# A gated cross-attention and feed-forward layer on eight cores: x in half tiles, first layer norm by single tiles, squares in two parts, two chunks interleaved

### What does this kernel compute?

```python
def fake_quant(x, scale, zp):
    return (jnp.clip(jnp.round(x / scale + zp), 0, 255) - zp) * scale

# x (2, 1024, 2048), ctx (2, 2048, 2048)
x = x + tanh(g_xattn) * matmul(fake_quant(layernorm(x), s1, z1), fake_quant(ctx, s2, z2))
n = layernorm(x)
e = norm(n, axis=-1); mask = e > 64.0          # a row's norm is at most sqrt(2048)
w = take_along_axis(lut4, idx4bit(qweight), 1) # 4 bit planes -> dense weight (2048, 2048)
y = where(mask, n @ w8.T, n @ w.T) + bias      # w8 likewise, by 8 bit planes
x = x + tanh(g_ffn) * y
```

### What was edited?

x is loaded in halves of a tile, each with a semaphore, and its statistics are taken half by half. LN1 is done for tile 0 alone, for tile 1 alone, then for tiles 2 and 3. ScalarE scales the first context piece behind the copies of tile 0. Chunk 0 of x1 is ordered by tile, each waiting for its own copies, and the row sums r are made for each pair. The squares of x1 are summed in two parts, columns 0 to 1535 and 1536 to 2047. Chunks 2 and 3 of the two pairs are interleaved on TensorE, and the transposes of unit weights and of LN2 rows stand at other places among them. Two transposes of rows go to other PSUM banks. ScalarE makes leaves from unit 9 on instead of unit 8, unit 7 is transposed ahead of the first full-width unit, and later units at other places. VectorE's selects are dealt out anew. The core of the diff:

```diff
+Q1_BANKS = (2, 3, 4, 5, 2, 5, 3, 5)
...
-FILL_AFTER = {8: 7, 10: 8, 13: 9, 16: 10, 19: 11, 22: 12, 24: 13, 26: 14, 28: 15}
-SUBTRACT_AFTER = {half + 1: m for half, m in FILL_AFTER.items() if m != UNITS - 1}
-X1_AFTER = {0: (0, 1), 2: (2, 3), 4: (4, 5), 5: (6, 7)}
+FILL_AFTER = {9: 8, 12: 9, 15: 10, 18: 11, 20: 12, 23: 13, 25: 14, 28: 15}
+SUBTRACT_AFTER = {8: 7} | {half + 1: m for half, m in FILL_AFTER.items() if m != UNITS - 1}
+SQUARES = tuple((t, part) for pair in PAIRS for part in range(2) for t in pair)
+X1_AFTER = {0: (0, 1), 2: (2, 3), 3: (4, 5), 5: (6, 7)}
...
 def act_leaves(n):
 
-    return (0, 3) if n >= 8 else (0,) if n == 0 else ()
+    return (0, 3) if n >= 9 else (0,) if n == 0 else ()
...
-            return acc_half[:, n if n < BANKS else 2 + n % 2]
+            v = Q1_BANKS[n]
+            return acc_half[:, v] if v < BANKS else tp_half[:, v - BANKS]
...
-                sp.dma_start(xs[:, t], x_v[t]).then_inc(x_in[t], 16)
+                for h in range(2):
+                    half = slice(h * UI, (h + 1) * UI)
+                    sp.dma_start(xs[:, t, half], x_v[t][:, half]).then_inc(x_in[t][h], 16)
...
             def root(n, t):
-                act.wait_ge(var_ready, n if n < 3 else 2 * n - 2)
+                act.wait_ge(var_ready, n if n < 4 else 2 * n - 3)
                 A.activation(ln[:, ROOT, t], ln[:, NEG_VAR, t], ACT.Sqrt, scale=-1.0).then_inc(root_ready, 1)
...
-                act.wait_ge(ln_ready, t // 2 + 1)
+                act.wait_ge(ln_ready, min(t, 2) + 1)
...
-            def x1_square(t):
-                act.wait_ge(shift_ready, 2)
-                act.wait_ge(x1_added, nth(CH - 1, t))
-                if t:
-
-                    act.wait_ge(x1_squared, t)
-                A.activation(unread[:, :], xs[:, t], ACT.Square, bias=shift[:, t:t + 1], accum_out=squares[:, t:t + 1]).then_inc(x1_squared, 1)
+            def x1_square(t, part):
+
+                act.wait_ge(shift_ready, 3)
+                act.wait_ge(x1_added, nth(CH - 1 if part else CH - 2, t))
+                v = slice((CH - 1) * NC, D) if part else slice(0, (CH - 1) * NC)
+                if t or part:
+
+                    act.wait_ge(x1_squared, SQUARES.index((t, part)))
+                A.activation(unread[:, v], xs[:, t, v], ACT.Square, bias=shift[:, t:t + 1],
+                             accum_out=squares[:, part, t:t + 1]).then_inc(x1_squared, 1)
...
-            root(1, slice(0, 2))
-            ctx_scale(0, 0)
+            root(1, slice(0, 1))
             scale(0)
-            scale(1)
+            root(2, slice(1, 2))
             q1_copy(0)
             q1_copy(1)
-            root(2, slice(2, 4))
+            ctx_scale(0, 0)
+            scale(1)
             q1_copy(2)
             q1_copy(3)
+            root(3, slice(2, 4))
             scale(2)
             ctx_scale(0, 1)
+            q1_copy(4)
+            q1_copy(5)
             scale(3)
-            for n in range(4, HALVES):
-                q1_copy(n)
+            q1_copy(6)
+            q1_copy(7)
             ctx_scale(0, 2)
             r_high()
...
@@ -531,25 +544,27 @@
             for j in range(PIECES):
                 ctx_scale(1, j)
             ctx_scale(2, 0)
+            ctx_scale(2, 1)
             w_high(0)
-            ctx_scale(2, 1)
+            ctx_scale(2, 2)
             w_low(0)
-            ctx_scale(2, 2)
             ctx_scale(2, 3)
+            w_high(1)
             ctx_scale(3, 0)
-            w_high(1)
+            w_low(1)
             ctx_scale(3, 1)
-            w_low(1)
+            x1_square(0, 0)
+            x1_square(1, 0)
             ctx_scale(3, 2)
+            w_high(2)
             ctx_scale(3, 3)
-            x1_square(0)
-            w_high(2)
-            x1_square(1)
             w_low(2)
-            root(3, slice(0, 2))
+            x1_square(0, 1)
+            x1_square(1, 1)
             w_high(3)
+            w_low(3)
+            root(4, slice(0, 2))
             n_rows(0)
-            w_low(3)
             n_high(0)
             n_rows(2)
             n_high(1)
@@ -559,12 +574,14 @@
             n_high(3)
             n_low(2)
             n_low(3)
-            x1_square(2)
-            x1_square(3)
-            root(4, slice(2, 4))
+            x1_square(2, 0)
+            x1_square(3, 0)
+            x1_square(2, 1)
+            x1_square(3, 1)
             w_high(4)
+            root(5, slice(2, 4))
+            w_low(4)
             n_rows(4)
-            w_low(4)
             n_rows(6)
...
-            def x_stats(t):
-                dve.wait_ge(x_in[t], 16)
-                for j in range(4):
+            def x_stats(t, h):
+                dve.wait_ge(x_in[t][h], 16)
+                for j in range(2 * h, 2 * h + 2):
                     a = step(V.bn_stats(st1[:, t, j], xs[:, t, j * NC:(j + 1) * NC]))
-                after(a)
-                step(V.bn_aggr(mv1[:, t], st1[:, t].rearrange("p a n -> p (a n)")))
+                if h == 1:
+                    after(a)
+                    step(V.bn_aggr(mv1[:, t], st1[:, t].rearrange("p a n -> p (a n)")))
...
                 step(V.scalar_tensor_tensor(off[:, t], lnp[:, SUM, t], 1.0 / D, shift[:, t], ALU.mult, ALU.add))
+                dve.wait_ge(x1_squared, SQUARES.index((pair[-1], 0)) + 1)
+                step(V.tensor_scalar(square_rest[:, t], squares[:, 0, t], 1.0 / D, EPS, ALU.mult, ALU.add))
             def normal_n(n, pair, between):
 
                 t = slice(pair[0], pair[-1] + 1)
-                dve.wait_ge(x1_squared, pair[-1] + 1)
-                after(step(V.tensor_scalar(lnp[:, SQ_EPS, t], squares[:, t], 1.0 / D, EPS, ALU.mult, ALU.add)))
+                dve.wait_ge(x1_squared, SQUARES.index((pair[-1], 1)) + 1)
+                after(own.n)
+                after(step(V.scalar_tensor_tensor(lnp[:, SQ_EPS, t], squares[:, 1, t], 1.0 / D, square_rest[:, t], ALU.mult, ALU.add)))
...
-            x_stats(0)
-            x_stats(1)
-            normal_q1(1, slice(0, 2))
-            some(2)
-            x_stats(2)
-            x_stats(3)
-            normal_q1(2, slice(2, 4), lambda: some(1))
-            some(5)
-            some(8)
-            some(2)
+            x_stats(0, 0)
+            x_stats(0, 1)
+            normal_q1(1, slice(0, 1))
+            x_stats(1, 0)
+            x_stats(1, 1)
+            normal_q1(2, slice(1, 2))
+            x_stats(2, 0)
+            some(1)
+            x_stats(2, 1)
+            x_stats(3, 0)
+            x_stats(3, 1)
+            normal_q1(3, slice(2, 4))
+            some(15)
             x1_chunk(0)
             some(6)
             x1_chunk(1, PAIRS[0])
             dve.wait_ge(bias_in, 16)
             step(V.tensor_scalar(ro[:, 1], bia[:, :], col(TF), None, ALU.mult))
-            some(5)
+            some(3)
             x1_chunk(1, PAIRS[1])
-            some(3)
+            some(6)
             x1_chunk(2, PAIRS[0])
-            some(4)
+            some(8)
             x1_chunk(3, PAIRS[0])
+            mean_n(PAIRS[0])
             some(1)
-            mean_n(PAIRS[0])
-            some(2)
-            normal_n(3, PAIRS[0], lambda: some(1))
+            normal_n(4, PAIRS[0], lambda: some(1))
             x1_chunk(2, PAIRS[1])
             some(5)
             x1_chunk(3, PAIRS[1])
+            mean_n(PAIRS[1])
             some(1)
-            mean_n(PAIRS[1])
-            some(2)
-            normal_n(4, PAIRS[1], lambda: some(1))
+            normal_n(5, PAIRS[1], lambda: some(1))
...
             def q1_fill(n):
                 pe.wait_ge(row_scaled, n // 2 + 1)
-                if n >= BANKS:
-
-                    pe.wait_ge(q1_out, 3 if n == 4 else 4 if n == 5 else n - 1)
+                if n >= 4:
+
+                    pe.wait_ge(q1_out, n - 1 - Q1_BANKS[n - 1::-1].index(Q1_BANKS[n]) + 1)
...
-            def row_sums():
-
-                pe.wait_ge(q1_out, HALVES)
+            def row_sums(pair):
+
+                pe.wait_ge(q1_out, 2 * pair[-1] + 2)
+                m = slice(pair[0] * P, (pair[-1] + 1) * P)
                 for k in range(KT):
-                    last = T.matmul(tp[:, 0], ones[:, 0:P], q1T[:, :, k], start=k == 0, stop=k == KT - 1)
+                    last = T.matmul(tp[:, 0, m], ones[:, 0:P], q1T[:, pair[0]:pair[-1] + 1, k], start=k == 0 and pair[0] == 0,
...
                 for t in tiles:
+                    if c == 0:
+                        pe.wait_ge(q1_out, 2 * t + j // 2 + 1)
...
             p0, p1 = PAIRS
-            for n in range(4):
-                q1_fill(n)
-            x1_piece(0, 0, p0)
-            for n in range(4, HALVES):
-                q1_fill(n)
+            q1_fill(0)
+            q1_fill(1)
+            x1_piece(0, 0, (0,))
+            q1_fill(2)
+            q1_fill(3)
+            x1_piece(0, 0, (1,))
+            row_sums(p0)
+            q1_fill(4)
+            q1_fill(5)
             x1_piece(0, 1, p0)
-            x1_piece(0, 0, p1)
-            x1_piece(0, 1, p1)
```

(59 more changed lines are left out.)

### What did one profiled run look like?

How to read it: one execution, slowest core, us unless ns; L and a number is a source line. 1 busy time by engine, 2 the same in 40 slices (tenths; PEclk the granted TensorE clock), 3 DMA queues, 4 the chain that set the end, 5 groups by cost and what they waited for, 6 DMA issues and landing times.

```text
span 251.3 us, 3100 instructions; the slowest of 8 cores (248.6 to 251.3 us)
## 1 busy us (share of the span) xinstructions
PE 199.0 (79%) x1105; PEld 112.2 (45%) x1105; DVE 199.9 (80%) x301; ACT 144.5 (57%) x132; POOL 150.7 (60%) x139
## 2 busy tenths in 40 slices
PE   0006549989999799975997599899999999498794
PEld 0005143434545344543786298455545444154341
DVE  4989999729969958982299960799999999999921
ACT  8448795288687656566864734687364452417130
POOL 8692399300495909986049860488577976878000
PEclk9999776999999999999799999999999999679999
DMA  4999995249999500000000100101001010010011
GB/s 102 302 365 318 302 286 172 87 164 235 296 339 345 177 3 1 3 0 0 3 0 0 44 0 3 40 1 42 3 0 43 0 44 0 0 43 5 37 44 42
DMA packets 13507, 24.45 MB, mean 97 GB/s; under 512 B 2736, under 2 KB 3760, under 8 KB 12976
## 3 DMA queue, kind: packets, MB, share of 16 engines
q1 hardware_dynamic: 13488, 24.19, 30.0%
HBM read 22.09 MB, written 2.10 MB: 96 GB/s over the span
## 4 chain that ended last, share of the span: by engine, by line
PE 53%; DVE 21%; ACT 12%; issue 8%; DMA 4%; SPq 1%; POOL 0%; DVEq 0%; ACTq 0%; POOLq 0%
PE acc L942 21%; DVE leaf L697 14%; DMA xs<-x 4%; PE tp L865 4%; PE acc L972 4%; PE acc L974 3%; PE acc L973 3%; ACT area L505 3%; DVE st L727 3%; PE acc L954 3%; PE acc L956 3%; PE acc L955 3%; ACT area L441 2%; DVE mk L676 2%; PE tp L872 2%
## 5 line engine op out<-in xcount | busy, mean ns | idle before, releaser
L332 POOL TENSOR_SCALAR leaf<-b,lutd,lut 128x1024 f32<-128x1024 uint8 x111 | 131.7, 1195 | 66.8 <-PE tp L865 37.8
L697 DVE COPY_PREDICATED leaf<-mk,leaf 128x1024 f32<-128x1024 uint8 (+1 forms) x119 | 143.1, 1243 | 14.6 <-ACT leaf L399 10.2
L942 PE MATMUL acc<-area,q_area 128*128 128x512 f16 x256 | 63.3, 396 | 5.0 <-ACT q_area L418 3.6
L942 PEld LDWEIGHTS acc<-area,q_area 128*128 128x128 f16 x256 | 25.7, 101 | 36.5 <-issue 8.0
L441 ACT ACTIVATE area<-area,par,der 128x2048 uint8<-128x2048 f32 x16 | 33.0, 2089 | 2.8 <-DMA area<-ctx 2.8
L972 PE MATMUL acc<-area 128*128 128x512 f16 x64 | 25.2, 394 | 6.8 <-ACT area L458 6.8
L454 ACT ACTIVATE area<-tp 128x1024 f16<-128x1024 f32 (+1 forms) x9 | 8.4, 929 | 31.3 <-PE tp L865 31.3
L838 PE MATMUL acc<-ident,area 128*128 128x128 f16 x64 | 6.8, 287 | 24.2 <-ACT area L412 20.6
L974 PE MATMUL acc<-area 128*128 128x512 f16 x64 | 25.3, 395 | 0.0
L973 PE MATMUL acc<-area 128*128 128x512 f16 x64 | 25.3, 395 | 0.0
L399 ACT ACTIVATE leaf<-b,lut,lutd 128x1024 f32<-128x1024 uint8 x17 | 20.2, 1232 | 6.9 <-DVE leaf L697 4.1
(11 more groups left out here) (114 smaller groups left out, 262.8 us busy)
## 6 DMA issues: line engine op xcount, KB each, us to landing
area<-ctx SPq DMA_DIRECT2D x16, 1024.0 KB, 10.5
xs<-x SPq DMA_DIRECT2D x4, 1024.0 KB, 13.1
out<-q_area SPq DMA_DIRECT2D x8, 256.0 KB, 2.0
qw<-planes SPq DMA_DIRECT2D x4, 256.0 KB, 7.3
lut<-lut SPq DMA_DIRECT2D x1, 64.0 KB, 3.8
par<-par SPq DMA_DIRECT2D x1, 3.0 KB, 2.9
bia<-bias SPq DMA_DIRECT2D x1, 4.0 KB, 14.2
```

The lines of the kernel that those rows point to most:

```text
L332: G.tensor_scalar(leaf[:, i] if i else first_leaf(n), b0_bytes(n), lutd[:, n // 2, i:i + 1], lut[:, n // 2, 2 * i:2 * i + 1], ALU.mult, AL ...
L697: V.copy_predicated(L[dst][:, part], mk_bytes[:, bit - 1, part], L[src][:, part]).then_inc(selected, 1)
L942: last = T.matmul(bank(c, t), q1T[:, t, k], q2[:, c % 2, k], start=k == 0, stop=k == KT - 1)
```

### How long did it take before?

| what | value |
|---|---|
| time, median of 3 | 253.81 us (253.07 to 254.44) |
| time of the profiled execution | 253.1 us |
| its span, slowest core (all cores) | 251.3 us (248.6 to 251.3) |
| TensorE busy | 199.0 us, 79% |
| VectorE busy | 199.9 us, 80% |
| GpSimd busy | 150.7 us, 60% |
| ScalarE busy | 144.5 us, 57% |
| DMA | 24.45 MB, mean 97 GB/s |

### What was predicted before the run?

Bounds: TensorE idle before the first row tile, VectorE's waits for squares around LN2, and its wait for unit 8's leaf. Terms 3 + 6 + 2 = 11 us, 253.8 to about 243 us, range 236 to 250.

### Did it help?

Change in run time: -1.3%.

The changed kernel takes 250.52 us, the median of 4 runs (250.35 to 251.53), against 254.12 us for the kernel before beside it: a ratio of 0.9872 with a 95% interval of 0.9829 to 0.9915. It is faster by 1.3% (3.6 us between the medians), where 4.3% was forecast.

The account below looks back on a forecast made before the run.

Parts of the forecast that it names:

- the front: Before TensorE's first transpose: second tile's statistics and context scaling leave the path, about 4 us, counted as 3.
- the leaf of unit 8: From 145 to 160 us: GpSimd makes unit 8's leaves, saving 6 of VectorE's 10.2 us wait for ScalarE's leaf.
- LN2: Around LN2, 110 to 145 us: split squares and interleaved chunks save 2 of 9.6 us of idle TensorE.
- The added LN1 chain: On VectorE at the front: a fourth small LN1 chain of about 2 us, so 3 us counted instead of about 4.
- about 10 us of slack: TensorE's slack behind unit 8's leaf, appearing only after 210 us (31.4 of 42 busy); then TensorE sets the end.
- That this wait would stay: Around LN2: P1 squares still stand behind ScalarE's row copies, so most of VectorE's 9.9 us wait for squares stays.

### Why was the prediction right in its direction and wrong in its size?

The kernel became faster, by 3.6 us (254.1 to 250.5) where 11 were forecast (3 for the front, 6 for the leaf of unit 8, 2 for LN2).

The main cause of the gain is two parts that add. The front alone (LN1 by single tiles, the context scaling behind) brought the kernel before from 254.4 to 250.7 us, and the leaf alone (GpSimd makes unit 8's leaves) to about 250.3 us; both without any other part took 246.8 us, a ratio of 0.9722 (0.9658 to 0.9785) to the kernel before. The main cause of the miss is that the rest of the change costs about what one of these brings: the whole change takes 250.5 us, a ratio of 0.9872 (0.9829 to 0.9915). That is half of the 7.4 us that are missing; the other half is that the terms for the leaf and for LN2 were too large. The cost has two places. The later transposes of weight units stand where they cost a core 2.8 us, 1.7 of them through TensorE's clock. And on the slowest core TensorE was granted 1.2 GHz behind waits for LN2's rows. With the later transposes put back to their old places the kernel took 248.5 us, with TensorE's waits of LN2 filled 249.1, with both 246.0.

Below, unit n's transpose is TensorE's transpose of weight unit n; those of units 0 and 5 part the program into a front, the stage around LN2 and a tail up to the last matmul.

**The front, forecast 3 us: right.** With the front alone the first transpose, unit 0's and unit 5's all start 3.0 to 3.1 us earlier, by the medians of the eight cores (unit 0's at 61.3 instead of 64.4 us). The added LN1 chain did not take it back.

**The leaf, forecast 6 of 10.2 us: mechanism right, size too large.** By the medians of the cores the tail shrank by 4.4 us with the leaf alone (100.6 to 96.2), and by as much where the front was already in (100.7 to 96.2). Some 0.8 us of it is the clock: on the core of the kernel before that was at full clock throughout the tail took 99.8 us, and the other seven had a spell of 1.2 GHz in it. The 6 us rested on about 10 us of slack that TensorE was said to have behind 210 us. The slack was misread: the window up to 252 us has 10.5 us of idle TensorE, but 4.0 of them lie behind the last matmul, where nothing can be gained. Of the rest, part is waits for ScalarE's low copies of the last units, which stay (5.3 us in four waits with the later transposes at their old places). Nor did VectorE's wait go: 4.5 us for GpSimd's own leaves and 1.2 us for unit 9's came in place of the 10.2, since GpSimd could not make any leaf of unit 8 ahead of the first, which waits for unit 5's transpose.

**LN2, forecast 2 us: wrong; it was worth 0.2 us at most.** From unit 0's transpose to unit 5's a core at full clock took 81.3 us in the changed kernel and 81.5 before; by the medians of the cores it took 82.0, 0.6 us longer than before. On the first pair the interleaving did bring something: with the later transposes at their old places unit 4's transpose started at 116.1 us, against 119.0 us with the front and the leaf alone. At the transpose of the second pair's second row half both kernels stand at 130.1 us again. With the interleaving that transpose waits for a row that GpSimd scales (core 0 of the changed kernel):

```profile
PE tp L915 <- POOL q_area L360: 2.4, 1, 2.4
```

GpSimd takes that row behind leaves of unit 7, these wait for VectorE's selects, and VectorE still waits 8.3 us for the second pair's squares. That this wait would stay was in the forecast; that it would hold GpSimd, and through it TensorE, was not.

**The places of the unit transposes: in the diff, in no term of the sum.** That is the step that failed most. Unit 12's transpose stands a whole unit of products earlier than before and unit 14's half a unit, so TensorE waits for selects in two pieces of 2.9 and 2.7 us. The waiting as a sum did not grow (7.2 us, against 7.4 in the old places, where most of the time goes into shorter waits for ScalarE's copies), so a count of waits shows no loss. The tail does: 99.0 us with the new places and 96.2 with the old ones.

The loss stands behind one transpose. VectorE makes one unit's selects after the other without a gap (9.9 us a unit), and unit 14's transpose waits for them in either order. Where it starts, and what follows, in us; "waits of LN2 filled" is the changed kernel with matmuls that nobody reads in TensorE's waits of LN2, "old places" the one with the later transposes where they stood before:

| kernel, core | clock 197 to 206 us | unit 5's to unit 14's transpose | clock 221 to 226 us | unit 14's transpose to last matmul |
|---|---|---|---|---|
| changed, core 0 | 0.81 | 78.4 | 0.72 | 20.52 |
| changed, core 5 | 1.00 | 78.4 | 0.67 | 20.20 |
| changed, waits of LN2 filled, core 4 | 0.65 | 78.5 | 1.00 | 18.85 |
| changed, waits of LN2 filled, core 7 | 0.88 | 78.4 | 1.00 | 18.86 |
| changed, old places of transposes, core 0 | 1.00 | 78.5 | 1.00 | 17.69 |

A low clock ahead of unit 14's transpose cost nothing here: TensorE only waits less there (2.73 us on core 0 of the changed kernel, 3.24 on core 5). Behind it the clock costs 1.7 us (20.52 against 18.85). Core 0 of the changed kernel there (start, duration, line; the products start 0.42 or 0.43 us apart at first and 0.22 us apart from 223.77 on):

```profile
220.31 1.97 PE L889 MATMUL tp<-ident,leaf 128*128 128x128 f32 x8 [2.73 <-DVE leaf L714]
222.07 0.63 PE L996 MATMUL acc<-area 128*128 128x512 f16 x1
222.50 0.63 PE L997 MATMUL acc<-area 128*128 128x512 f16 x1
222.93 0.63 PE L998 MATMUL acc<-area 128*128 128x512 f16 x1
...
223.77 0.38 PE L997 MATMUL acc<-area 128*128 128x512 f16 x1
223.99 0.38 PE L998 MATMUL acc<-area 128*128 128x512 f16 x1
```

The Trainium skill, on the page "TensorE: Matmul & The Clock Gate", section "Wait — 56ns, not 53.3ns?", gives 426.7 and 215.7 ns between starts of 512-column matmuls at the two rates. The trace agrees, with its 0.42 and 0.22 us.

The other 1.2 us (18.85 against 17.69) are there at full clock. The edit names their source, though no run takes it by itself: half a unit of products, 12 matmuls of 0.22 us or 2.6 us, stood ahead of this transpose and now stands behind it, where it takes the place of a wait of 1.3 us for ScalarE's copies. That leaves about 1.3 us, an estimate from these rows.

**The slowest core: in no term either.** The metric is the slowest of eight, and the change drew the cores apart. The slowest was 1.2 us above the median core before and 3.2 us after, in the profiled executions. Of these 3.2 us 1.3 stand ahead of LN2: unit 0's transpose starts at 62.3 us on the slowest core, core 6, and at 60.9 us by the median; why is not known. From there to unit 5's transpose it takes 84.0 us, where core 0 takes 81.3. It waits 2.10 us for GpSimd's row and is then low for the rest of the second pair's LN2; on core 0 the same work follows at full clock. The windows of the two, core 6 first:

```profile
132.00:144.00 12.00, 8.15 (x31) 4.50 (x30) 11.76 (x11) 6.84 (x7) 6.08 (x6) 0.57 0.10 23
```

```profile
132.00:144.00 12.00, 8.48 (x66) 6.73 (x67) 11.78 (x10) 6.01 (x8) 5.03 (x5) 1.00 0.09 23
```

At 0.57 for 12 us the core loses 5.2 us of full-speed time, part of it in waits. Matmuls that nobody reads, put into these waits, brought the clock to 1.00 on all cores there, and no core then took more than 82.2 us between the two transposes. By itself that took the time from 250.5 to 249.1 us, with intervals that overlap (0.9700 to 0.9843 against 0.9829 to 0.9915). With the old places as well the time was 246.0 us and the slowest core was 0.6 to 1.8 us above the median core in its four executions. That the clock falls behind these waits is shown by the filled waits; how its loss divides between time on the slowest core and time that later waits would have taken anyway stays open.

By the medians of the eight cores in the profiled executions, unit 0's transpose came 3.5 us earlier, the stage from it to unit 5's took 0.6 us longer, and the tail 1.7 us less (4.4 for the leaf, less 2.8 for the places). That makes 4.6 us, beside 4.7 us by which the median core fell (250.1 to 245.4). The slowest core fell by 2.7 us.

### What carries over to other kernels?

A list of waits is not a list of costs: two orders with the same sum of waiting differed by 2.8 us on a core. What counted was what stood behind the wait for unit 14's selects, whose end VectorE sets: half a unit of products that could have gone ahead of it, and a spell of 1.2 GHz (1.7 us). A spell of the same kind ahead of that wait cost nothing. So each line of a diff that moves a transpose or a wait of TensorE needs a term in the sum, with the work and the clock behind it, and on eight cores the term of the slowest one. Idle time behind the last matmul is no slack. Try the parts of a bundle by themselves: here two of them took 246.8 us, and the whole 250.5.

### What did the runs show of the hardware that was not expected?

The same wait in the same program left one core at full clock and another at half: core 0 waited 2.44 us for GpSimd's row and stayed at 1.00, core 6 waited 2.10 us and was granted 0.57 in the 12 us from 132 us on. So did the wait for unit 14's selects in the kernel with filled waits of LN2: behind 2.41 us core 0 was granted 0.75 from 221 to 226 us, behind 2.43 us core 7 1.00. The order of the work alone does not say which core it hits; in four executions of the changed kernel the slowest core was once core 2, twice core 6 and once core 7. The Trainium skill, on the page "TensorE: Matmul & The Clock Gate", section "HAM oscillation — how this bites in real kernels", tells of a matmul kernel whose clock falls where TensorE idles between groups of matmuls. The trace agrees: 0.57 behind the wait on core 6, and 1.00 on all cores there once the waits were filled with matmuls that nobody reads.
